# Four row scans and linear attention: waits taken out, loads issued at given rows, scan ends reordered

## The edit

- In the scans VectorE and GpSimd wait no more at every step for the source row; VectorE waits once for each piece of the input and once at the start of a scan. GpSimd's difference waits only for the high state. In `high_state` and `low_state` the wait for TensorE is the last one; `new_row` has none but at a scan's end.
- The input comes in four pieces, not three, and the fourth piece, the weights of scans 2 to 4 and the constants are issued when given rows of the first scan are done.
- In the two upward and leftward scans the last step's high products come behind the low products of the step before, and the last two steps have no filling product. Two of the last four half rows of scan 2 are made behind the first states of scan 3. The copy of the folded projections goes from VectorE to ScalarE, at step 3 of scan 3.
- `token_major` and ScalarE's copies behind it come 4 steps later.

```diff
+TURNED_AFTER = 2 * SLAB + SLAB // 2
...
-        x_loaded = [sem(f"x_loaded{n}") for n in range(3)]
+        x_loaded = [sem(f"x_loaded{n}") for n in range(4)]
         w_loaded = [sem(f"w_loaded{k}") for k in range(SCANS)]
...
-        X_PIECES = (CH, 4 * CH, H)
+        X_PIECES = (CH, 4 * CH, 10 * CH, H)
...
             sp.dma_start(wts[:, 0], conv_w[0]).then_inc(w_loaded[0], 16)
-            for n, end in enumerate(X_PIECES[1:], 1):
-                first = X_PIECES[n - 1]
-                sp.dma_start(images[0][:, first:end, :], x[:, first:end, :]).then_inc(x_loaded[n], 16)
-            for k in range(1, SCANS):
-                sp.dma_start(wts[:, k], conv_w[k]).then_inc(w_loaded[k], 16)
+            for n in (1, 2):
+                here = slice(X_PIECES[n - 1], X_PIECES[n])
+                sp.dma_start(images[0][:, here, :], x[:, here, :]).then_inc(x_loaded[n], 16)
+            sp.wait_ge(row_done, rows(0, 5))
+            sp.dma_start(wts[:, 1], conv_w[1]).then_inc(w_loaded[1], 16)
+            sp.wait_ge(row_done, rows(0, 14))
+            here = slice(X_PIECES[2], X_PIECES[3])
+            sp.dma_start(images[0][:, here, :], x[:, here, :]).then_inc(x_loaded[3], 16)
+            sp.wait_ge(row_done, rows(0, 19))
+            sp.dma_start(wts[:, 2], conv_w[2]).then_inc(w_loaded[2], 16)
+            sp.wait_ge(row_done, rows(0, 33))
+            sp.dma_start(wts[:, 3], conv_w[3]).then_inc(w_loaded[3], 16)
+            sp.wait_ge(row_done, rows(0, 42))
             for to, of in ((cst[:, :], consts), (rows_cst[:, :, :], places)):
                 sp.dma_start(to, of).then_inc(consts_loaded, 16)
+            sp.wait_ge(row_done, rows(0, 52))
             for to, of in ((wqk[:, :, :], w_qk), (wv[:, :], w_v), (wo[:, :], w_o), (norm[:, :], norms)):
...
                 pool.wait_ge(high_ready, states(k, s))
-                if k == 0:
-                    pool.wait_ge(x_loaded[x_piece(s)], 16)
-                elif k == 2:
-                    pool.wait_ge(columns_turned, 4 * SLABS)
-                    pool.wait_ge(row_done, rows(1, STEPS))
-                else:
-                    pool.wait_ge(row_done, rows(k - 1, max(1, STEPS - s)))
                 nc.gpsimd.tensor_tensor(rest_ring[:, step_of(k, s) % RING, :], source_row(k, s), high_of(k, s), ALU.subtract)\
...
-            def fill(k):
+            def fill(k, s):
+                if k % 2 and s >= STEPS - 1:
+                    return
...
                     pe.wait_ge(w_low_ready[k], 2 if k == 0 else TAPS)
+                if k % 2 and s == STEPS - 1:
+                    pe.wait_ge(high_ready, states(k, s))
                 pe.wait_ge(down_ready, states(*before_step(k, s)))
...
                                      start=False, stop=False, skip_group_check=True)
-                fill(k)
+                fill(k, s)
                 pe.wait_ge(low_ready, states(*before_step(k, s)))
...
-                    if s < STEPS:
+                    if s < STEPS - k % 2:
                         high_products(k, s + 1)
...
                     low_products(k, s)
-                    if k == SCANS - 1 and s >= 2 * SLAB and s % SLAB in (0, 1):
-                        token_major(2 * (s // SLAB - 2) + s % SLAB)
+                    if k % 2 and s == STEPS - 1:
+                        high_products(k, STEPS)
+                    if k == SCANS - 1 and s >= TURNED_AFTER and (s - TURNED_AFTER) % SLAB < 2:
+                        token_major(2 * ((s - TURNED_AFTER) // SLAB) + (s - TURNED_AFTER) % SLAB)
                     if k == SCANS - 1 and s == STEPS - 1:
...
-                if k == 0:
+                if k == 0 and x_piece(s) != x_piece(s - 1):
                     dve.wait_ge(x_loaded[x_piece(s)], 16)
-                elif k == 2:
-                    dve.wait_ge(columns_turned, 4 * SLABS)
-                    dve.wait_ge(row_done, rows(1, STEPS))
-                else:
-                    dve.wait_ge(row_done, rows(k - 1, max(1, STEPS - s)))
+                if k and s == 1:
+                    dve.wait_ge(row_done, rows(1, STEPS) if k == 2 else rows(k - 1, STEPS - 1))
...
+                wait_for_source(k, s)
                 dve.wait_ge(high_done, step_of(k, s))
-                wait_for_source(k, s)
                 nc.vector.scalar_tensor_tensor(out=high_of(k, s), in0=convolved(k, s), scalar=0.0, in1=source_row(k, s),
...
+                dve.wait_ge(rest_ready, rests(k, s))
                 dve.wait_ge(conv_done, step_of(k, s))
-                dve.wait_ge(rest_ready, rests(k, s))
                 nc.vector.scalar_tensor_tensor(out=low_of(k, s), in0=convolved(k, s), scalar=0.0,
...
+            def turned_half(s, pw):
+                r = row_of(1, s)
+                ph, jh = r % 2, r // 2
+                nc.vector.scalar_tensor_tensor(
+                    out=images[2][rows_of[ph], pw::2, jh], in0=convolved(1, s)[rows_of[pw], :], scalar=0.0,
+                    in1=source_row(1, s)[rows_of[pw], :], op0=ALU.max, op1=ALU.add).then_inc(row_done, 1)
...
-                dve.wait_ge(conv_done, step_of(k, s))
-                wait_for_source(k, s)
+                if s == STEPS and k % 2:
+                    dve.wait_ge(conv_done, step_of(k, s))
                 if turned_by_dve(k, s):
-                    r = row_of(k, s)
-                    ph, jh = r % 2, r // 2
                     for pw in range(2):
-                        nc.vector.scalar_tensor_tensor(
-                            out=images[2][rows_of[ph], pw::2, jh], in0=convolved(k, s)[rows_of[pw], :], scalar=0.0,
-                            in1=source_row(k, s)[rows_of[pw], :], op0=ALU.max, op1=ALU.add).then_inc(row_done, 1)
+                        turned_half(s, pw)
                 else:
...
                     dve.wait_ge(columns_turned, 4 * SLABS)
-                    dve.wait_ge(row_done, rows(1, STEPS))
+                    dve.wait_ge(row_done, rows(1, STEPS) - 2)
                 nc.vector.tensor_copy(high_of(k, 0), images[k][:, 0, :]).then_inc(high_ready, 1)
...
                 if k == 2:
+                    low_state(1, STEPS - 1)
+                    turned_half(STEPS - 1, 0)
+                    dve.wait_ge(conv_done, step_of(1, STEPS))
+                    turned_half(STEPS, 0)
                     first_state(2)
+                    turned_half(STEPS - 1, 1)
                     first_low_state(2)
-                    dve.wait_ge(fold_done, 1)
-                    nc.vector.tensor_copy(fold[:, :], fold_ps[:, 0:HEADS * C]).then_inc(fold_ready, 1)
+                    turned_half(STEPS, 1)
                 for s in range(1, STEPS + 1):
...
                     if s > 1:
-                        low_state(k, s - 1)
-                        new_row(k, s - 1)
+                        if (k, s) != (1, STEPS):
+                            low_state(k, s - 1)
+                            new_row(k, s - 1)
                     elif k % 2:
...
                             spread(0, stats1, 0, STAT_RUNS - 2)
-                if k % 2:
+                if k == SCANS - 1:
                     new_row(k, STEPS)
...
                                 low_of_weights(kk, i // 2)
+                    if (k, s) == (2, 3):
+                        act.wait_ge(fold_done, 1)
+                        act.activation(fold[:, :], fold_ps[:, 0:HEADS * C], ACT.Copy).then_inc(fold_ready, 1)
                     if k == 1 and s >= SLAB and s % 2 == 0:
...
                             turn_columns(SLABS - 1, s % 2, pw)
-                    if k == SCANS - 1 and s >= 2 * SLAB and s % SLAB in (1, 2):
-                        token_rows(2 * (s // SLAB - 2) + s % SLAB - 1)
+                    if k == SCANS - 1 and s > TURNED_AFTER and (s - 1 - TURNED_AFTER) % SLAB < 2:
+                        token_rows(2 * ((s - 1 - TURNED_AFTER) // SLAB) + (s - 1 - TURNED_AFTER) % SLAB)
                     if k == SCANS - 1 and s >= STEPS - 3:
...
```

## The program it belongs to

```python
def step(prev, cur):
    new = cur + jax.nn.relu(_row_conv(prev, K))
    return (new, new)
...
y = _dir_scan(y, k_td, reverse=False)
y = _dir_scan(y, k_dt, reverse=True)
yt = jnp.swapaxes(y, 1, 2)
yt = _dir_scan(yt, k_lr, reverse=False)
yt = _dir_scan(yt, k_rl, reverse=True)
...
xn = group_norm(x, gn1_w, gn1_b)
q, k, v = jnp.split(conv1x1(xn, w_qkv), 3, axis=1)
q, k = elu(q) + 1, elu(k) + 1
out = q @ (k.T @ v) / (q @ k.sum() + EPS_ATTN)      # per head
return group_norm(conv1x1(out, w_out), gn2_w, gn2_b) + x
```

## The kernel as it stood

| | |
|---|---|
| time, median of 3 runs | 209.54 us (208.47 to 210.6) |
| the profiled execution's own time | 209.2 us |
| its span, slowest core (core 1) | 207.3 us (cores 204.3 to 207.3) |
| busy PE / PEld / DVE / ACT / POOL | 184.7 / 153.2 / 147.4 / 103.4 / 88.5 us |
| granted TensorE clock, cores | 0.932 to 0.967 |
| 0 to 8 us: DMA engines' share | 0.73 |
| 8 to 24 us: DMA engines' share, clock | 0.43, 0.68 |
| 156 to 164 us: PE busy of 8.00 us, clock | 5.54 us, 0.62 |

### Its profile

How to read it: one execution, slowest core, us unless ns; L and a number is a source line. 1 busy time by engine, 2 the same in 40 slices (tenths; PEclk the granted TensorE clock), 3 DMA queues, 4 the chain that set the end, 5 groups by cost and what they waited for, 6 DMA issues and landing times.

```text
span 207.3 us, 11493 instructions; the slowest of 8 cores (204.3 to 207.3 us)
## 1 busy us (share of the span) xinstructions
PE 184.7 (89%) x4405; PEld 153.2 (74%) x4405; DVE 147.4 (71%) x842; ACT 103.4 (50%) x382; POOL 88.5 (43%) x311
## 2 busy tenths in 40 slices
PE   6779999999999999899999999999996899998910
PEld 1668999888888987688888888888876568954300
DVE  0755667777777667777777777777874787677963
ACT  3335666435777767333333333444443656982022
POOL 8345576548664443244344344343432201744030
PEclk9885899999999999879999999999995899997995
DMA  5980000000000000000000001211211000000005
GB/s 133 253 199 8 5 8 3 5 3 3 6 3 5 3 6 6 0 6 3 6 5 3 5 3 26 53 36 44 53 36 42 9 0 3 0 0 3 0 2 202
DMA packets 5942, 6.17 MB, mean 30 GB/s; under 512 B 1216, under 2 KB 4800, under 8 KB 5888
## 3 DMA queue, kind: packets, MB, share of 16 engines
q1 hardware_dynamic: 5744, 5.38, 10.2%
q10 hardware_dynamic: 144, 0.07, 0.1%
HBM read 3.02 MB, written 1.05 MB: 20 GB/s over the span
## 4 chain that ended last, share of the span: by engine, by line
PE 77%; DVE 9%; issue 5%; DMA 5%; ACT 1%; POOL 1%; DVEq 0%; SPq 0%
PE bank L486 27%; PE bank L503 15%; PE bank L497 14%; PE bank L477 8%; PE bank L630 3%; DMA low_high<-low_rows 3%; PE bank L693 3%; DMA image<-x 2%; PE bank L601 2%; PE bank L616 1%; PE bank L683 1%; PE bank L660 1%; DVE fin L958 1%; DVE agg L845 1%; DVE high_ring L740 1%
## 5 line engine op out<-in xcount | busy, mean ns | idle before, releaser
L497 PE MATMUL bank<-down_ring,w_low 128*128 128x32 f16 x1260 | 69.9, 177 | 0.0
L387 POOL TENSOR_TENSOR rest_ring<-image,high_ring 128x32 f32<-128x32 f32 x187 | 45.9, 245 | 55.7 <-DVE high_ring L740 53.8
L967 ACT ACTIVATE down_ring<-high_ring 128x32 f16<-128x32 f16 x189 | 43.0, 227 | 49.3 <-DVE high_ring L740 46.3
L486 PE MATMUL bank<-high_ring,w_high 128*128 128x32 f16 x945 | 55.2, 180 | 5.1 <-DVE high_ring L740 3.3
L477 PE MATMUL bank<-warm 128*128 128x128 f16 x252 | 55.9, 222 | 0.0
L503 PE MATMUL bank<-low_ring,w_high 128*128 128x32 f16 x945 | 54.2, 179 | 1.3 <-issue 1.2
L747 DVE SCALAR_TENSOR_TENSOR low_ring<-bank,rest_ring 128x32 f16<-128x32 f32 x187 | 35.8, 192 | 27.2 <-PE bank L503 14.8
L497 PEld LDWEIGHTS bank<-down_ring,w_low 128*128 128x128 f16 x1260 | 49.8, 97 | 0.0
L486 PEld LDWEIGHTS bank<-high_ring,w_high 128*128 128x128 f16 x945 | 36.4, 97 | 17.8 <-DVE high_ring L740 4.2
L503 PEld LDWEIGHTS bank<-low_ring,w_high 128*128 128x128 f16 x945 | 37.1, 97 | 2.4 <-DVE low_ring L747 0.2
L740 DVE SCALAR_TENSOR_TENSOR high_ring<-bank,image 128x32 f16<-128x32 f32 x187 | 35.6, 190 | 2.8 <-PE bank L486 1.5
(11 more groups left out here) (115 smaller groups left out, 205.2 us busy)
## 6 DMA issues: line engine op xcount, KB each, us to landing
wts<-conv_w SPq DMA_DIRECT2D x4, 320.0 KB, 9.8
image<-x SPq DMA_DIRECT2D x1, 768.0 KB, 8.2
out<-fin SPq DMA_DIRECT2D x3, 256.0 KB, 2.5
high_ones<-high_rows SPq DMA_DIRECT2D x14, 32.0 KB, 2.3
low_high<-high_rows SPq DMA_DIRECT2D x14, 32.0 KB, 2.5
low_high<-low_rows SPq DMA_DIRECT2D x14, 32.0 KB, 1.9
rows_cst<-places SPq DMA_DIRECT2D x1, 256.0 KB, 11.7
out<-fin SPq DMA_DIRECT2D x2, 128.0 KB, 1.9
```

The lines of the kernel that those rows point to most:

```text
L387: nc.gpsimd.tensor_tensor(rest_ring[:, step_of(k, s) % RING, :], source_row(k, s), high_of(k, s), ALU.subtract)\
L486: last = nc.tensor.matmul(convolved(k, s)[:, to], w_high[:, k, d, :], high_of(*before_step(k, s))[:, of], start=n == 0, stop=False, skip_g ...
L497: nc.tensor.matmul(convolved(k, s)[:, to], w_low[:, k, d, :], down_of(*before_step(k, s))[:, of], start=False, stop=False, skip_group_chec ...
L967: act.activation(down_of(k, s), high_of(k, s), ACT.Copy, scale=1.0 / LOW_SCALE).then_inc(down_ready, 1)
```

## Expected

The prediction took the scans' chain of TensorE's high products and VectorE's high state, 0.57 us a step, as the bound, with gains only at the seams: 2.0 + 1.0 + 0.8 + 0.2 - 0.2 = 3.8 us, giving 205.7 us, range 203.4 to 208.2 us.

## Measured

New time over old: 1.077, so slower.

The changed kernel takes 227.38 us (median of 4 runs, 225.27 to 229.02) where the kernel before takes 209.49 us: 1.077 times the time, 95% interval 1.067 to 1.087 over the runs of both kernels that no slower die disturbed (for this kernel 225.27 and 225.99 us, with a granted clock of 0.65 to 0.83 on their cores). It is some 16 us slower, and 3.8 us less had been forecast.

A forecast was written before the change was run, and what follows sets the result against it.

The forecast's parts named there:

- nothing for the steady steps: In the 250 steady steps: waits taken out had long been met, a single wait also starts 0.04 us behind; no gain.
- one loop, high products and high state: In the scans: TensorE's five high products and VectorE's high state form the 0.57 us step; other operations run beside it.
- The seams: At the start, gather, scan changes and scan ends, outside the steady steps: all the gain, 2.0 + 1.0 + 0.8 + 0.2 - 0.2 = 3.8 us.
- Loads spread over the first scan: TensorE's 1.18 us stop at 15.92 us, read as instructions late behind loads: about 1.0 us saved, the least certain term.
- Transposing products 4 steps later: TensorE's 1.89 us wait for gathered rows at 158.29 us: four steps give 2.3 us of slack, saving about 2.0 us.
- Second to third scan: Between these scans: 0.3 us for moved half rows, 0.3 us for low products moved ahead, 0.2 us for the fold's copy.
- The long met waits: Waits taken out of the scans: long met already, so nothing was given for them in the 250 steady steps.
- the exchange at the end of the fourth scan: At the fourth scan's end: the same exchange as between the second and third scans, a gain of 0.2 us.
- -0.2 us for ScalarE: At the fourth scan's end: ScalarE's token copies now fall beside the last half rows, taking 0.2 us back.
- The rival named in the prediction: At later load bursts: each starves TensorE 1.18 us, four or five times, giving about 210.5 us; no separate chance given.

## Review

### Why the prediction was wrong

**The main cause: the exchanged waits of the low state.** In VectorE's low state the change wrote the wait for GpSimd's difference (`rest_ready`, always met by then) first and the wait for TensorE's low products (`conv_done`) second. The build lets the first wait ride on the operation and makes the second an instruction of its own, so the one wait still open in every step, that for TensorE, stood alone ahead of the operation. VectorE's low state then started 0.11 us after TensorE's end instead of 0.04 us, in a loop that TensorE and VectorE close once a step: 0.645 us instead of 0.575 us, 250 times, 17.5 us. With these two lines put back and all else of the change kept, the kernel took 204.08 us, 0.977 of the kernel before; with these two lines exchanged in the kernel before, 230.52 us, 1.104 of before; with an open wait set apart in the same way ahead of the high state (0.11 us behind its products there too), 224.73 us.

**The step that failed: nothing for the steady steps.** The prediction reasoned that the waits taken out had long been met, and that an operation with a single wait starts 0.04 us behind its releaser as well, and gave nothing for the 250 steady steps. As far as it goes this holds: with only the long met waits taken out of the kernel before the steady step stayed at 0.575 us, and the kernel took 208.19 us against 208.45 us (ratio 0.997, interval 0.994 to 1.001). But the change did more than take waits out. It exchanged two that stay, and the prediction didn't ask which of them is the open one and what carries it. The row of the single wait showed only the cheap case. The trace of the kernel before already held the clue: the instructions that wait alone, 250 of them, stood on the line of the second wait of the low state, the one for the difference, which was always met.

**The loop was read too narrowly.** The prediction named one loop, high products and high state, and put the low state beside it. The rows of the kernel before show the low loop to be as long: products at 100.35, low state at 100.67, next products at 100.92, 0.57 us. A loop beside the critical one is free only while it is shorter. This one had no slack (from the low state's end to the next low products it is 0.06 us before, and 0.06 us in the changed kernel, whose step it sets), so 0.07 us on it went straight into the step, and it held up the high state as well, since VectorE works in order.

**The clock came on top.** The prediction had no term for it. The granted clock, 0.93 to 0.97 over the cores before, was 0.65 to 0.90 after, with TensorE waiting longer in each step; with the two lines put back it was 0.95 to 0.97. A steady step of the changed kernel took 0.645 us at the full clock of 2.4 GHz and 0.67 us at 1.2 GHz. The changed kernel is about 21 us above the one with the lines put back (1.077 - 0.977 = 0.100 of 208.45 us), of which 17.5 us are the 0.07 us; at 0.02 us a step, a clock that is low in half of 250 steps gives some 3 us, an estimate.

**The seams, where the forecast of 3.8 us lay, were buried, and their sum was near in part by luck.** With the two lines put back the change gave 208.45 - 204.08 = 4.4 us, but not from the forecast's terms alone.
- Loads spread over the first scan, 1.0 us forecast: the stop of TensorE without a releaser, 0.9 to 2.0 us in the cores before, is gone (one of 0.3 us is left on one core); with the loads as before and only the long met waits out it stayed (0.9 to 3.4 us). That instructions came late behind the loads is the likely reading, and wasn't tested by itself.
- Transposing products 4 steps later, 2.0 us forecast: the wait of 1.89 us for a gather is gone. On other cores it had been 0.5 us or less, so the term was right for the slowest core only.
- Second to third scan, 0.8 us forecast: 2.93 us became 2.51 us, so 0.42 us.
- The long met waits, nothing forecast: in the kernel before VectorE stood four times in the scans without a releaser, 1.1 us in all, and on every core six steps of the first three scans took 0.85 to 0.97 us. With only these waits taken out, what the three scans take above 0.575 us a step (their ends and TensorE's one stop left aside) fell from 2.9 to 0.9 us, and with the whole change but the two exchanged lines it is 1.0 us. So some 2 us came from where nothing was forecast.
- The end: from the last high state to the end of the span 46.0 us before and 46.9 us with the lines put back, on the slowest cores (medians of the 8 cores 45.7 and 46.1 us), so up to 0.9 us were given back; the forecast had +0.2 us for the exchange at the end of the fourth scan and -0.2 us for ScalarE. What of this the later copies of ScalarE cost wasn't taken apart.

**The rival named in the prediction** (each later burst of loads stops TensorE for 1.18 us, about 210.5 us) didn't happen: no such stop stands in the changed kernel's waits on any of the 8 cores.

### What to carry to other kernels

Where two waits stand ahead of one operation, find out which of them the build puts on the operation, and let it be the one that comes last in time; the trace tells, by the source line of the instructions that only wait. In this loop of a few products and one small operation, 0.07 us a step (17.5 us) was more than all seams together, so follow every loop of the step for its slack before calling it covered. When a change mixes an exchange with removals, weigh the exchange by itself.

### What the runs showed of the hardware that was not expected

- An open wait that stands by itself ahead of a VectorE operation costs 0.07 us more than one that the operation carries (0.11 against 0.04 us behind TensorE's modelled end), in both operations tried. A met one that stands by itself costs nothing in the steady step, but with the met ones out, single steps of 0.85 to 0.97 us and VectorE's stops without a releaser were gone, 2.0 us in three scans.
- The lower clock came with the slower loop: 0.65 to 0.90 and 0.70 to 0.83 in the two kernels with the exchanged waits, 0.64 to 0.84 with the high state's wait apart, and 0.93 or more in the three with steps of 0.575 us. The low clock stretched a step by some 0.02 us only: five products of the changed kernel took 0.31 to 0.32 us at 1.2 GHz and 0.29 us at 2.4 GHz.
